# One-hot operands of an edge count, laid out class by class, in a graph network on one core

## The chip, the cores and the metric

The kernel runs on one core of a Trainium2 chip. The metric is the device time of one execution, in microseconds (us). Three runs of the kernel before are shown.

## The reference, cut to what matters

Four graph layers run one after another on 3,125 nodes of 128 values. The same 50,000 edges (`src`, `dst`, sorted by `dst`) serve all four, and each edge has 128 attributes that only the second layer reads.

```python
h = relu(layernorm(x)); x = x + gcn_two_convolutions(h, edges)
h = relu(layernorm(x)); x = x + three_rounds_of_messages(h, edge_attr, edges)
h = relu(layernorm(x)); x = x + attention_over_edges(h, edges)
h = relu(layernorm(x)); x = x + gcn_two_convolutions(h, edges)
```

Two things in it concern this case. The second layer encodes every edge once, `e = layernorm(gelu(edge_attr @ w_edge + b_edge))`. And the first, third and fourth layers sum over edges, which the kernel does by multiplying with the matrix A of edge counts: A[r, s] is the number of edges from node s to node r.

## The kernel before, in words

After the edges are brought into 25 windows of 125 receiving nodes, `encode_and_count` (L783) does two jobs in one software pipeline of 100 steps. One job encodes 500 edges a step, as four tiles of 125. The other counts edges: four steps make one window's block of A, and a step takes six, six, six or eight of the 25 classes of senders (a class is 125 nodes; `FIRST` and `COUNT`, L789; the 26th column is padding). So a step has 6.5 classes on average.

For the count, the tile `cell` holds, for each window and class, up to 128 edges, one to a partition: the sender's row within its class and the receiver's row within its window, plus one, and 0 where there is none. VectorE compares these with the constant `K.number`, which holds 1 to 128 down its rows, the same in each of 38 columns. The two results are one-hots: `oh_s` (L949, first form) and `oh_r` (second form), both of shape [128 edges, 128 rows, 8 classes], so that the rows of one class lie eight bfloat16 values apart. TensorE then multiplies, class by class (L871): `oh_r` of the class is the stationary operand, 125 columns of `oh_s` are the moving one, and the product is the class's 128 x 125 block of counts in `ps_c`.

The order of work is written out by hand. `pipeline(eng, count, stages)` (L759) gives each engine a list of stages with a lead: in round c the engine does each stage for step c + lead, in the order of the list, four rounds to a loop body.

- SP (the queue of transfers, L822): load of raw edges for c + 4 (L832, 256 KB in rows of 512 bytes, waits until the tile was transposed four steps earlier), store of the counts of c - 1 (L843, about 200 KB, waits for `taken`), store of the encoded edges of c - 4 (L837, 512 KB, waits for `low_ready`).
- TensorE (L856): transposes of c + 1 into `ps_in` (L862), bias and linear part of c (L880, L883), transposes back of c - 3 (L892), count of c (L871).
- ScalarE (L900): copy of `ps_in` for c + 1 (L905), GELU of c (L918), high half of the encoded edges of c - 4 (L924), counts of c out of `ps_c` (L911, waits for `counted`).
- GpSimd (L929): the root of the variance of c (L936).
- VectorE (L940): the sender's one-hots for c + 1 (L949, waits until the count of two steps earlier has read the buffer), statistics of c (L956), the receiver's one-hots for c + 1 (L949), moments of c (L964), first half of the normalising of c - 1 (L980), variance of c (L970), second half, and the low half of c - 4 (L989).

Four buffers hold the raw edges, two each of the one-hots, and `ps_c` is single: the count of c waits until ScalarE has taken that of c - 1. Later stages (L1201, L1217, L1699 among them) are not touched.

Of the kernel before, what the change touches and what calls it, by code (L numbers as in the profile page):

```python
# [17 lines left out]
BF16 = mybir.dt.bfloat16  # L18
ALU = mybir.AluOpType
# [4 lines left out]
R = 125  # L24
W = N // R
# [41 lines left out]
def at_least(eng, sem, index):  # L67

    if index.x is not None or index.offset > 0:
        eng.wait_ge(sem, index.value)  # L70
# [404 lines left out]
CLASSES = W  # L475
SPAN = 38
SLABS = TILES // SPAN
CELL = 2 * (CLASSES + 1)
# [280 lines left out]
def pipeline(eng, count, stages):  # L759

    leads = [lead for lead, _ in stages]
    begin, end = 4 - min(leads), count - max(leads)
    rounds = (end - begin) // 4

    def peeled(c):
        for lead, f in stages:
            if 0 <= c + lead < count:
                f(Index(None, offset=c + lead), (c + lead) % 4, Index(None, offset=(c + lead) // 4))  # L770

    for c in range(-max(leads), begin):
        peeled(c)
    with eng.Fori(0, rounds) as i:
        for j in range(4):
            for lead, f in stages:
                first = begin + j + lead
                f(Index(i, 4, first), first % 4, Index(i, 1, first // 4))
    for c in range(begin + 4 * rounds, count - min(leads)):
        peeled(c)  # L780


def encode_and_count(nc, ctx, K, attr, attr_by_window, w_edge, b_edge, edges, cells, a_dram):  # L783
# [5 lines left out]
    FIRST, COUNT = (0, 6, 12, 18), (6, 6, 6, 8)  # L789
    with Part(nc, "encode", ctx) as p:  # L790
        wt, bias = p.sb("wt", [D, D]), p.sb("bias", [1, B, D])
        bias_h, bias_l, ones = p.sb("bias_h", [1, B * D], F32R), p.sb("bias_l", [1, B * D], F32R), p.sb("ones", [1, TILE], F32R)
        two, four = range(2), range(4)
# [6 lines left out]
        var, rstd = [p.sb(f"var{b}", [TILE, B]) for b in two], [p.sb(f"rstd{b}", [TILE, B]) for b in two]  # L800
        power = p.sb("power", [TILE, B])
        cell = p.sb("cell", [128, W, CELL], BF16)
        oh_s, oh_r = ([p.sb(f"{n}{b}", [128, 128, 8], BF16) for b in two] for n in ("oh_s", "oh_r"))
        a_sb = [p.sb(f"a_sb{m}", [128, 8 * R], BF16) for m in four]
        ps_in = [p.ps(f"ps_in{b}", [128, 512]) for b in two]
        ps_lin = [p.ps(f"ps_lin{b}", [128, B, D]) for b in two]
# [1 line left out]
        ps_c = p.ps("ps_c", [128, 2, 512])  # L808
        consts, powered, turned, copied, lin, gelued, moments, rooted, norm_done, back, high_ready, low_ready = (
            p.sem(n) for n in ("consts", "powered", "turned", "copied", "lin", "gelued", "moments",  # L810
                               "rooted", "norm_done", "back", "high_ready", "low_ready"))
        begun, chain, bias_split, cell_in, hot, counted, taken = (
            p.sem(n) for n in ("begun", "chain", "bias_split", "cell_in", "hot", "counted", "taken"))
        raw_in = [p.sem(f"raw_in{m}") for m in four]
        stored = [p.sem(f"stored{m}") for m in four]
        a_out = [p.sem(f"a_out{m}") for m in four]
# [2 lines left out]
        def tiles(t):  # L819
            return t[:, 0:B * TILE].rearrange("p (k l) -> p k l", l=TILE)  # L820
# [34 lines left out]
        @block.tensor  # L855
        def _(pe):  # L856
            def transpose_in(c, m, n):
                b = m % 2
                at_least(pe, raw_in[m], n * 16 + 16)
                at_least(pe, copied, c - 1)  # L860
                for k in range(B):
                    ins = nc.tensor.transpose(tiles(ps_in[b])[:, k, :], raw[m][:, k, :], K.ident[0:TILE, 0:TILE])  # L862
                ins.then_inc(turned, 1)

            def count(c, m, n):
                b = m % 2
                at_least(pe, hot, c * 2 + 2)
                at_least(pe, taken, c)
                per = COUNT[m] // 2
                for k in range(COUNT[m]):  # L870
                    ins = nc.tensor.matmul(ps_c[:, k // per, (k % per) * R:(k % per + 1) * R], oh_r[b][:, :, k], oh_s[b][:, 0:R, k],  # L871
                                           start=(k % per == 0), stop=(k % per == per - 1), skip_group_check=True)
                ins.then_inc(counted, 1)

            def linear(c, m, n):
                b = m % 2
                at_least(pe, copied, c + 1)
                at_least(pe, gelued, c - 1)
                for part in (bias_l, bias_h):
                    nc.tensor.matmul(ps_lin[b][0:TILE, :, :].rearrange("p k d -> p (k d)"), ones[:, :], part[:, :],  # L880
                                     start=part is bias_l, stop=False, skip_group_check=True)
                for k in range(B):
                    ins = nc.tensor.matmul(ps_lin[b][0:TILE, k, :], raw_t[b][:, k, :], wt[:, :], start=False, stop=k == B - 1,  # L883
                                           skip_group_check=True)
                ins.then_inc(lin, 1)

            def transpose_back(c, m, n):
                b = m % 2
                at_least(pe, norm_done, c + 1)
                at_least(pe, low_ready, c - 1)  # L890
                for k in range(B):
                    ins = nc.tensor.transpose(tiles(ps_out[b])[:, k, :], normed[b][:, k, :], K.ident[0:TILE, 0:TILE])  # L892
                ins.then_inc(back, 1)

            pe.wait_ge(consts, 16 * (B + 1))
            pe.wait_ge(bias_split, 3)
            pipeline(pe, STEPS, [(1, transpose_in), (0, linear), (-3, transpose_back), (0, count)])

        @block.scalar
# [39 lines left out]
        @block.vector  # L939
        def _(dve):  # L940
            def one_hots(k):
                def f(c, m, n):
                    b = m % 2
                    if k == 0:
                        at_least(dve, counted, c - 1)
                    oh, rows = ((oh_s, R), (oh_r, 128))[k]
                    at_k = k * (CLASSES + 1) + FIRST[m]
                    spot = cell[:, bass.ds(n.value, 1), at_k:at_k + COUNT[m]].to_broadcast([128, rows, COUNT[m]])
                    nc.vector.tensor_tensor(oh[b][:, 0:rows, 0:COUNT[m]], K.number[:, 0:rows, 0:COUNT[m]], spot, ALU.is_equal).then_inc(hot, 1)  # L949
                return f  # L950

            def take_stats(c, m, n):
                b = m % 2
                at_least(dve, gelued, c + 1)
                for k in range(B):
                    ins = nc.vector.bn_stats(stats[b][:, k, :], act_out[m][:, k, :])  # L956
                ins.then_inc(chain, 1)

            def take_moments(c, m, n):
                b = m % 2  # L960
                at_least(dve, chain, c * 2 + 1)
                dve.sem_inc(begun, 1)
                for k in range(B):
                    ins = nc.vector.bn_aggr(mv[m][:, k, :], stats[b][:, k, :])  # L964
                ins.then_inc(chain, 1)

            def take_variance(c, m, n):
                b = m % 2
                at_least(dve, chain, c * 2 + 2)
                nc.vector.tensor_scalar(var[b][:, :], mv[m][:, :, 1:2].rearrange("p b c -> p (b c)"), LN_EPS, None,  # L970
                                        ALU.add).then_inc(moments, 1)

            def normalise(half):
                def f(c, m, n):
                    b = m % 2
                    if half == 0:
                        at_least(dve, rooted, c + 1)
                        at_least(dve, back, c - 1)
                    for k in range(half * B // 2, (half + 1) * B // 2):
                        ins = nc.vector.tensor_scalar(normed[b][:, k, :], act_out[m][:, k, :], mv[m][:, k, 0:1],  # L980
                                                      rstd[b][:, k:k + 1], ALU.subtract, ALU.mult)
                    if half:
                        ins.then_inc(norm_done, 1)
                return f

            def take_low(c, m, n):
                b = m % 2
                at_least(dve, high_ready, c + 1)
                nc.vector.tensor_tensor(both[m][:, 1, :, :], tiles(ps_out[b]), both[m][:, 0, :, :].bitcast(F32), ALU.subtract).then_inc(low_ready, 1)  # L989
            flat = bias[:, :, :].rearrange("p k d -> p (k d)")  # L990
            dve.wait_ge(consts, 16 * (B + 1))
            nc.vector.tensor_copy(ones[:, :], K.ones[0:1, 0:TILE]).then_inc(bias_split, 1)
            nc.vector.tensor_copy(bias_h[:, :], flat).then_inc(bias_split, 1)
            dve.wait_ge(bias_split, 2)
            nc.vector.tensor_tensor(bias_l[:, :], flat, bias_h[:, :].bitcast(F32), ALU.subtract).then_inc(bias_split, 1)
            dve.wait_ge(cell_in, 16)
            pipeline(dve, STEPS, [(1, one_hots(0)), (0, take_stats), (1, one_hots(1)), (0, take_moments), (-1, normalise(0)),
                                  (0, take_variance), (-1, normalise(1)), (-4, take_low)])

# [1142 lines left out]
```

## Time and profile before

| | |
|---|---|
| runs shown | 3710.06 us median of three (3709.07 to 3712.97) |
| profiled execution | 3707.1 us, of which the span of the core 3705.4 us |
| granted TensorE clock, mean over the span | 0.919 |
| busy over the span | TensorE 3177.4 us (86%), VectorE 2359.1 (64%), ScalarE 1824.3 (49%), GpSimd 1391.6 (38%) |
| the stage that the diff touches | from about 295 to 766 us of the span |

The views of a profile are read as follows. PE is TensorE's matmuls, PEld its weight loads, DVE VectorE, ACT ScalarE, POOL GpSimd, SP the engine that only issues transfers. Times in a timeline are us from the start of the span; a duration over several instructions ("x6") runs from the first start to the last end, and the ends of matmuls are modelled, so that the next start is the better mark. What stands in brackets is idle time before the instruction and what ended it. PEclk is the share of TensorE's full clock of 2.4 GHz that was granted, 1.00 or 0.50 at any moment. The DMA share is a mean over 16 engines.

### The profile page before, as it was taken

The page shows a single profiled execution, that of the slowest core. Times are in us where ns is not written, and L with a number is a line of the kernel's source. Part 1 is how long each engine was busy: PE and PEld are TensorE (multiplying, and loading weights), DVE is VectorE, ACT ScalarE, POOL GpSimd, SP SyncE. Part 2 cuts the span into 40 slices and gives each one's busy share as a digit, 9 for nine tenths or more (in the row PEclk, how much of TensorE's full clock was granted, in tenths as well). Part 3 has the DMA queues.
Part 4 walks back from the last instruction along what each step waited for, and adds up shares of the span by engine and source line. Part 5 has one row for each costly group of instructions (what it writes and reads, how often), then busy time and mean ns, then how long its engine had stood idle before and what let it go on. Part 6 is the DMA issues. An engine that isn't in the chain of part 4 may idle for free. (4 is left out here: it accounts for less than half of the span.)

```text
span 3705.4 us, 94613 instructions
## 1 busy us (share of the span) xinstructions
PE 3177.4 (86%) x24240; PEld 2868.2 (77%) x24240; DVE 2359.1 (64%) x6776; ACT 1824.3 (49%) x4447; POOL 1391.6 (38%) x1398
## 2 busy tenths in 40 slices
PE   0627999949897999999799999979999993698987
PEld 0325777738674999999599999959999992697766
DVE  4765888852446666666566666656666666896453
ACT  1233555525305666666466666646666661574000
POOL 0001222200003777776277777627777761000000
PEclk9557999969998999999899999989999996899989
DMA  0003666638443777776377777637777771220534
GB/s 28 1 2 125 217 216 216 214 112 293 173 158 103 216 215 214 214 215 194 102 216 215 214 215 214 196 101 216 214 215 214 214 197 38 88 87 27 185 127 150
DMA packets 462665, 608.49 MB, mean 164 GB/s; under 512 B 52804, under 2 KB 402943, under 8 KB 462459
## 3 DMA queue, kind: packets, MB, share of 16 engines
q1 hardware_dynamic: 398712, 422.13, 36.8%
q0 software_dynamic: 60128, 164.13, 16.5%
q10 hardware_dynamic: 3744, 21.28, 1.4%
q8 instruction: 36, 0.59, 0.1%
q14 instruction: 45, 0.37, 0.0%
HBM read 503.18 MB, written 104.16 MB: 164 GB/s over the span
## 5 line engine op out<-in xcount | busy, mean ns | idle before, releaser
L1677 POOL DMA_INDIRECT l_msg_got<-send_rows,l_msg_idx x1248 | 1239.1, 993 | 525.0 <-issue 469.8
L1821 ACT ACTIVATE l_msg_hid_t<-l_msg_ps,l_b 128x256 f32<-128x256 f32 x1248 | 522.8, 469 | 608.5 <-PE l_msg_ps L1770 608.5
L1779 PE MATMUL l_msg_ps<-l_w,l_msg_hid_t 128*128 128x128 f32 x4992 | 658.3, 274 | 0.0
L1779 PEld LDWEIGHTS l_msg_ps<-l_w,l_msg_hid_t 128*128 128x128 f32 x4992 | 609.9, 191 | 0.0
L1764 PE MATMUL l_msg_ps<-l_msg_edge,l_we_h 128*128 128x256 f32 x2496 | 598.8, 302 | 0.0
L1718 DVE TENSOR_TENSOR l_agg<-l_agg,l_msg_ps_a 125x256 f32 x627 | 264.0, 421 | 308.9 <-issue 308.9
L1217 PE MATMUL l_spread_ps<-l_spread_parts,l_spread_at 125*125 125x384 bf16 x2500 | 433.3, 332 | 28.1 <-DMA l_spread_at<-a_cols 22.0
L1705 DVE TENSOR_TENSOR l_msg_msg_b<-l_msg_ps,l_b 128x256 f32<-128x256 f32 x624 | 264.9, 425 | 300.7 <-PE l_msg_ps L1779 299.7
L1764 PEld LDWEIGHTS l_msg_ps<-l_msg_edge,l_we_h 128*128 128x128 f32 x2496 | 429.4, 190 | 0.0
L1217 PEld LDWEIGHTS l_spread_ps<-l_spread_parts,l_spread_at 125*125 125x125 bf16 x2500 | 342.4, 140 | 96.5 <-DMA l_spread_at<-a_cols 22.6
L1758 PE MATMUL l_msg_ps<-ident,l_msg_got 128*128 128x128 f32 x2496 | 376.4, 274 | 38.9 <-DMA l_msg_got<-send_rows,l_msg_idx 38.8
L1770 PE MATMUL l_msg_ps<-l_msg_oh_t,l_msg_near 125*128 125x256 f32 x2496 | 398.7, 282 | 0.0
L1812 ACT CAST l_msg_near<-l_recv_hl 125x512 fp32r x624 | 387.1, 620 | 2.9 <-issue 1.2
L1764 PE MATMUL l_msg_ps<-l_msg_edge,l_we_l 128*128 128x256 f32 x1248 | 351.1, 281 | 0.0
L1770 PEld LDWEIGHTS l_msg_ps<-l_msg_oh_t,l_msg_near 125*128 125x128 f32 x2496 | 341.1, 189 | 0.0
L1758 PEld LDWEIGHTS l_msg_ps<-ident,l_msg_got 128*128 128x128 f32 x2496 | 288.4, 141 | 42.2 <-DMA l_msg_got<-send_rows,l_msg_idx 42.2
L1788 PE MATMUL l_msg_ps_a<-l_msg_msg,l_msg_oh 128*128 128x256 f32 x1254 | 303.2, 324 | 5.7 <-DVE l_msg_msg L1710 4.9
L1710 DVE SCALAR_TENSOR_TENSOR l_msg_msg<-l_msg_msg_b,l_msg_msg 128x256 fp32r<-128x256 f32 x624 | 262.3, 420 | 3.4 <-ACT l_msg_msg L1827 3.3
L1827 ACT ACTIVATE l_msg_msg<-l_msg_msg_b 128x256 fp32r<-128x256 f32 x624 | 259.6, 416 | 6.7 <-DVE l_msg_msg_b L1705 6.7
L1699 DVE TENSOR_TENSOR l_msg_oh<-iota_f,rel 128x256 fp32r<-128x256 f32 x624 | 260.7, 418 | 0.0
L1764 PEld LDWEIGHTS l_msg_ps<-l_msg_edge,l_we_l 128*128 128x128 f32 x1248 | 238.2, 191 | 0.0
L936 POOL TENSOR_TENSOR encode_rstd<-encode_var,encode_power 125x4 f32<-125x4 f32 x100 | 103.5, 1035 | 356.7 <-DVE encode_var L970 356.7
(334 smaller groups left out, 4830.0 us busy)
## 6 DMA issues: line engine op xcount, KB each, us to landing
l_msg_edge<-edges SPq DMA_DIRECT2D x624, 256.0 KB
l_spread_at<-a_cols SPq DMA_DIRECT2D x75, 800.0 KB, 4.3
edges<-encode_both SPq DMA_DIRECT2D x100, 500.0 KB, 6.3
l_msg_rel_b<-rel_rows SPq DMA_DIRECT2D x624, 64.0 KB
encode_raw<-in_edge_attr SPq DMA_DIRECT2D x100, 250.0 KB
a_cols<-l_spread_at ACTq DMA_DIRECT2D x25, 800.0 KB
l_msg_got<-send_rows,l_msg_idx POOLq DMA_INDIRECT x1248
l_spread_a<-a_rows SPq DMA_DIRECT2D x25, 782.0 KB
```

The lines of the kernel that those rows point to most:

```text
L1217: ins = nc.tensor.matmul(ps[b][0:R, 0:3 * D], at_sb[m][0:R, s, 0:R], parts[:, s, :, :].rearrange("p c d -> p (c d)"), start=(s == 0), stop ...
L1677: pool.indirect_dma_start(got[m][:, h, :], None, p_dram, bass.IndirectOffsetOnAxis(ap=idx[m][:, h:h + 1], axis=0)).then_inc(gathered[m], 16)
L1705: nc.vector.tensor_tensor(msg_b[q][:, :, :], ps2[q][:, :, 0:D], M.b2[:, :].unsqueeze(1).to_broadcast([128, 2, D]), ALU.add).then_inc(biase ...
L1710: nc.vector.scalar_tensor_tensor(out=msg[q][:, :, 1, :], in0=msg_b[q][:, :, :], scalar=0.0, in1=msg[q][:, :, 0, :].bitcast(F32), op0=ALU.m ...
L1718: nc.vector.tensor_tensor(total, total, ps_a[q][0:R, 0:2 * D], ALU.add).then_inc(banked, 1)
L1758: ins = nc.tensor.matmul(ps1[q][:, c, h * 128:(h + 1) * 128], got[m][:, h, c * 128:(c + 1) * 128], K.ident[:, :], is_transpose=True, start ...
L1764: nc.tensor.matmul(out, weights[:, cols], edge[m][:, part, :], start=False, stop=False, skip_group_check=True)
L1770: ins = nc.tensor.matmul(out, near[q][:, part, cols], oh_t[q][0:R, :], start=False, stop=(c == 1 and part == 0), skip_group_check=True)
L1779: ins = nc.tensor.matmul(ps2[q][:, h, 0:D], hid_t[q][:, c, h * 128:(h + 1) * 128], M.w2[:, c, :], start=(c == 0), stop=(c == 1))
L1788: ins = nc.tensor.matmul(ps_a[q][:, 0:2 * D], oh[m][:, h, :], msg[q][:, h, :, :].rearrange("p c d -> p (c d)"), start=(h == 0), stop=(h == 1))
L1812: nc.scalar.copy(near[q][:, :, :], M.recv_hl[:, bass.ds(w, 1), :, :].rearrange("p a c h -> p (a c) h")).then_inc(near_ready, 1)
L1821: ins = nc.scalar.activation(hid_t[q][:, c, :], ps1[q][:, c, :], ACT.Relu, bias=M.b1[:, c:c + 1])
```

## The change

The one-hot tiles become [128 edges, 8 classes, 64 pairs, 2]: the 128 rows of one class now lie side by side, and both matmul operands are read as plain rows. For the comparison, a tile `lanes` holds 1 to 128 side by side, and a tile `spots` holds every value of `cell` twice in a row, so that the innermost two elements of all three operands of the comparison are neighbours. The sender's one-hots are made 128 rows long instead of 125. The two new tiles are filled once by VectorE, ahead of the pipeline, and a new semaphore `spread` is waited for.

```diff
-        oh_s, oh_r = ([p.sb(f"{n}{b}", [128, 128, 8], BF16) for b in two] for n in ("oh_s", "oh_r"))
+        spots, lanes = p.sb("spots", [128, W, CELL, 2], BF16), p.sb("lanes", [128, 64, 2], BF16)
+        oh_s, oh_r = ([p.sb(f"{n}{b}", [128, 8, 64, 2], BF16) for b in two] for n in ("oh_s", "oh_r"))
...
-                    ins = nc.tensor.matmul(ps_c[:, k // per, (k % per) * R:(k % per + 1) * R], oh_r[b][:, :, k], oh_s[b][:, 0:R, k],
+                    ins = nc.tensor.matmul(ps_c[:, k // per, (k % per) * R:(k % per + 1) * R],
+                                           oh_r[b][:, k, :, :].rearrange("p l t -> p (l t)"),
+                                           oh_s[b][:, k, :, :].rearrange("p l t -> p (l t)")[:, 0:R],
                                            start=(k % per == 0), stop=(k % per == per - 1), skip_group_check=True)
...
-                    oh, rows = ((oh_s, R), (oh_r, 128))[k]
-                    at_k = k * (CLASSES + 1) + FIRST[m]
-                    spot = cell[:, bass.ds(n.value, 1), at_k:at_k + COUNT[m]].to_broadcast([128, rows, COUNT[m]])
-                    nc.vector.tensor_tensor(oh[b][:, 0:rows, 0:COUNT[m]], K.number[:, 0:rows, 0:COUNT[m]], spot, ALU.is_equal).then_inc(hot, 1)
+                    oh, at_k, classes = (oh_s, oh_r)[k], k * (CLASSES + 1) + FIRST[m], COUNT[m]
+                    spot = spots[:, bass.ds(n.value, 1), at_k:at_k + classes, :].rearrange("p a c t -> p (a c) t")
+                    nc.vector.tensor_tensor(oh[b][:, 0:classes, :, :], lanes[:, :, :].unsqueeze(1).to_broadcast([128, classes, 64, 2]),
+                                            spot.unsqueeze(2).to_broadcast([128, classes, 64, 2]), ALU.is_equal).then_inc(hot, 1)
...
+            nc.vector.tensor_copy(lanes[:, :, :].rearrange("p l t -> p (l t)"),
+                                  K.number[:, :, 0:1].rearrange("p l a -> p (l a)")).then_inc(spread, 1)
             dve.wait_ge(cell_in, 16)
+            nc.vector.tensor_copy(spots[:, :, :, :].rearrange("p w c t -> p (w c) t"),
+                                  cell[:, :, :].rearrange("p w c -> p (w c)").unsqueeze(2).to_broadcast([128, W * CELL, 2])).then_inc(spread, 1)
+            dve.wait_ge(spread, 2)
```

## Rows read from the trace of the kernel before

**Rows 1.** Busy time by stretch: us, busy and instructions by engine, PEclk, DMA share, GB/s.

```profile
302.00:326.00 24.00, 22.30 (x84) 16.52 (x85) 9.19 (x43) 9.11 (x16) 3.28 (x3) 0.50 0.36 107
...
340.00:742.00 402.00, 394.18 (x2212) 288.32 (x2211) 342.99 (x1450) 223.70 (x453) 93.18 (x91) 0.93 0.63 216
```

**Rows 2.** Groups of instructions by form, 290 to 770 us.

```profile
L871 PE MATMUL encode_ps_c<-encode_oh_s,encode_oh_r 128*128 128x125 bf16 x650 | 164.0, 404 | 0.0
...
L949 DVE TENSOR_TENSOR encode_oh_r<-number,encode_cell 128x768 bf16<-128x768 bf16 x75 | 40.6, 542 | 0.0
...
L949 DVE TENSOR_TENSOR encode_oh_r<-number,encode_cell 128x1024 bf16<-128x1024 bf16 x25 | 16.9, 675 | 0.0
```

**Rows 3.** Waits of the SP queue, 340 to 742 us: total, times, longest.

```profile
SPq L837 <- DVE encode_both L989: 3.0, 8, 0.7
SPq L843 <- ACT encode_a_sb L911: 1.9, 1, 1.9
```

**Rows 4.** Timeline of SP, 652 to 657 us: start, duration, instruction.

```profile
652.12 0.38 SPq L832 DMA_DIRECT2D encode_raw<-in_edge_attr  x1
652.78 2.44 SPq L843 DMA_DIRECT2D a_rows<-encode_a_sb  x1
655.50 0.58 SPq L837 DMA_DIRECT2D edges<-encode_both  x1
```

**Rows 5.** Timeline of SP from the first load of the stage on.

```profile
297.78 11.00 SPq L832 DMA_DIRECT2D encode_raw<-in_edge_attr  x6
311.42 0.38 SPq L843 DMA_DIRECT2D a_rows<-encode_a_sb  x1
...
333.70 0.68 SPq L837 DMA_DIRECT2D edges<-encode_both  x1
...
338.37 0.51 SPq L832 DMA_DIRECT2D encode_raw<-in_edge_attr  x1
```

**Rows 6.** DMA queue, 298 to 314 us: packets, MB, share of 16 engines.

```profile
q1 hardware_dynamic: 3138, 1.68, 35.4%
```

**Rows 7.** One form of the tile raw: min/median/max ns, first and last start.

```profile
L832 SPq DMA_DIRECT2D encode_raw<-in_edge_attr x100: 287/606/2635, 297.8 to 737.3; - x100
```

**Rows 8.** Waits of TensorE for loads, 340 to 742 us.

```profile
PEld encode_ps_in L862 <- DMA encode_raw<-in_edge_attr: 6.0, 13, 0.8
```

**Rows 9.** Timeline of PE, 654 to 658 us.

```profile
654.06 1.52 PE L871 MATMUL encode_ps_c<-encode_oh_s,encode_oh_r 128*128 128x125 bf16 x6
655.39 0.61 PE L862 MATMUL encode_ps_in<-ident,encode_raw 125*128 125x125 f32 x4
...
658.00 1.52 PE L871 MATMUL encode_ps_c<-encode_oh_s,encode_oh_r 128*128 128x125 bf16 x6
```

**Rows 10.** Timeline of PE in a later stage, bf16 operands side by side.

```profile
841.71 0.61 PE L1201 MATMUL l_spread_ps_t<-ident,l_spread_a 128*128 128x128 bf16 x8
842.16 1.47 PE L1217 MATMUL l_spread_ps<-l_spread_parts,l_spread_at 125*125 125x384 bf16 x8
```

**Rows 11.** Timeline of PE, 314 to 326 us, granted clock 0.50.

```profile
314.11 1.55 PE L871 MATMUL encode_ps_c<-encode_oh_s,encode_oh_r 128*128 128x125 bf16 x6
...
319.43 1.54 PE L871 MATMUL encode_ps_c<-encode_oh_s,encode_oh_r 128*128 128x125 bf16 x6
...
324.74 1.04 PE L892 MATMUL encode_ps_out<-ident,encode_normed 125*128 125x125 f32 x4
325.57 0.64 PE L871 MATMUL encode_ps_c<-encode_oh_s,encode_oh_r 128*128 128x125 bf16 x2
```

**Rows 12.** Timeline of DVE at the start of the stage.

```profile
309.68 0.87 DVE L956 BATCH_NORM_STATS2 encode_stats<-encode_act_out 125x6 f32<-125x128 f32 x4 [8.80 <-ACT encode_act_out L918]
```

**Rows 13.** A float32 two-operand VectorE group of the page.

```profile
L1699 DVE TENSOR_TENSOR l_msg_oh<-iota_f,rel 128x256 fp32r<-128x256 f32 x624 | 260.7, 418 | 0.0
```

**Rows 14.** Timeline of DVE at the end of the stage.

```profile
748.09 0.87 DVE L956 BATCH_NORM_STATS2 encode_stats<-encode_act_out 125x6 f32<-125x128 f32 x4 [0.63 <-ACT encode_act_out L918]
...
751.60 0.87 DVE L956 BATCH_NORM_STATS2 encode_stats<-encode_act_out 125x6 f32<-125x128 f32 x4
```

More of the change, by code:

```diff
@@ L811, in encode_and_count @@
                                "rooted", "norm_done", "back", "high_ready", "low_ready"))
-        begun, chain, bias_split, cell_in, hot, counted, taken = (
-            p.sem(n) for n in ("begun", "chain", "bias_split", "cell_in", "hot", "counted", "taken"))
+        begun, chain, bias_split, cell_in, hot, counted, taken, spread = (
+            p.sem(n) for n in ("begun", "chain", "bias_split", "cell_in", "hot", "counted", "taken", "spread"))
         raw_in = [p.sem(f"raw_in{m}") for m in four]
```

## The prediction

> **What bounds the kernel now.** The changed code runs in one stage of the profile, from about 295 to 766 us, so I read that stage alone, in four views. First the busy time by stretch [rows 1]: from 340 to 742 us TensorE is busy 394.18 of 402.00 us and VectorE 342.99. Taken alone, this says that TensorE sets the pace. The groups by form [rows 2] add that the count (L871, 650 matmuls, 404 ns each) is TensorE's largest entry, and these are the operands that the change lays out anew.
>
> The other views say something else. The waits of the SP queue [rows 3] come to 3.0 + 1.9 = 4.9 us in 402: when SP reaches a transfer, what it waits for is nearly always there already. The reader should see in its timeline [rows 4] that SP goes from load (L832) to counts store (L843) to edges store (L837) without rest, and that the counts store alone keeps SP for 2.44 us. In the opening of the stage the same instruction takes 0.38 [rows 5]. So SP stands in a queue that is full. Six loads at the start are issued back to back over 11.00 us [rows 5], and while little but loads is under way, 1.68 MB move in 16 us, 105 GB/s, at a 35.4% share of 16 engines [rows 6]. A load of 500 rows of 512 B is 256 KB, hence about 2.4 us, on the equivalent of 35% of the engines: my estimate is that a load occupies five or six engines and leaves the others idle. Then the mean share of 0.63 in the steady stretch [rows 1] does not mean a third in hand: the engines that carry the loads are full.
>
> The pace follows. The eleventh load (c = 10) is issued at 338.37 [rows 5], the hundredth (c = 99) at 737.3 [rows 7]: 398.9 / 89 = **4.48 us a step**. TensorE needs less. A six-class step at full clock goes from count to count in 658.00 - 654.06 = 3.94 us, 1.33 of it the count (655.39 - 654.06) [rows 9], 0.222 per matmul. With 6.5 matmuls on average the step is 2.61 + 1.44 = 4.05. The rest is eaten by stretches at half clock (mean 0.93 [rows 1]), and by waits for loads: 6.0 us in 13 times [rows 8]. VectorE needs 342.99 / 402.00 x 4.48 = 3.82. So SP's queue is ahead of both as a bound, and TensorE's busy share hides that its instructions stretch between two others.
>
> **The change, part by part.**
>
> *Count matmuls.* Both operands are now side by side. Bf16 operands that lie so in a later stage go at (842.16 - 841.71) / 8 = 0.056 us each [rows 10], against 0.222 here. Per step 6.5 x 0.166 = 1.08 us leave TensorE: its step becomes 2.61 + 0.36 = 2.97. Bounds: 0.056 and 0.222 (nothing gained); I take 0.056, as columns, type and shape are those of that row. In the steady stretch this is worth nothing, since transfers cover it: the loads still come every 4.48 us, and TensorE stands idle for 1.5. What is late next is the same load. At most the 4.9 us of SP's own waits [rows 3] could go; I take 1 of them, since the queue behind those waits is seldom empty.
>
> *Opening.* Here transfers do not yet bind. SP issues the first edges store at 333.70 [rows 5], once VectorE has split step 0 (L989). It does that four steps late, behind the statistics of step 4, and these stand behind the linear part (L883) of step 4. TensorE gets there at the lower clock level (0.50 [rows 1], 1.2 GHz), without idle. Four counts (6 + 6 + 6 + 8 = 26 matmuls) stand before it. At 1.2 GHz I take twice 0.056, so they cost 26 x 0.112 = 2.9 instead of 26 x 0.222 = 5.8: 2.9 us at most. If the clock still rises at the same time of day, the steps pulled ahead run at the lower level, so part is lost: I take 2 us, bounds 0 and 2.9. From there on the full queue only starts that much sooner and everything after it moves with it.
>
> *One-hots.* The sender's grows from 750 to 768 and from 1000 to 1024 elements. The slope between the forms is (675 - 542) / 256 = 0.52 ns an element [rows 2], so 9 to 13 ns a step: VectorE 3.83, hidden under 4.48. The pattern of pairs, with one pair read 64 times, is not in the trace. Bounds: as now, or the price of a float32 operation, (418 - 143) / 256 = 1.07 ns an element [rows 13], with the fixed 143 ns from 542 - 768 x 0.52. I take the former, the nearer row, as the innermost run stays of step one. The other end is a rival.
>
> *New work at the start.* Two copies on VectorE (128 and 2,600 elements) and a wait on them. At 1.07 ns an element they are 0.3 + 2.9 us at most, and the one-hots behind them come later by as much. VectorE is idle for 8.80 us before 309.68 [rows 12], and the first count needs them only near that time: nothing. Without that cover it would be 3 us.
>
> *End.* From 748.09 to 751.60 VectorE goes on without a wait, and the normalising and the split of the last steps follow on it [rows 14]. The last counts stand beside this chain: 0; at most 14 matmuls x 0.166 = 2.3 us.
>
> Other queues are untouched: SP's, POOL's and ScalarE's instructions stay as they are, and no transfer changes. **Sum:** 1 + 2 = 3 us less (0 to 10 with every upper bound). The profiled execution has 3707.1 us, of which the span is 3705.4; it lies 3 us below the median of the runs, 3710.06, so I set the sum against the median: **3707 us**. About 0.2% (7.4 us) is what a measurement of this kernel can tell from no change.
>
> **The rivals.**
>
> *TensorE was the bound* (chance 0.06). Then the step falls to the next engine, VectorE's 3.83: (4.48 - 3.83) x 89 = 58 us, with the opening 3649. For it: 98% busy, and the costliest group is cut to a quarter. Against: SP hardly ever waits [rows 3] and TensorE does wait for loads [rows 8]. The page "Advanced Engine Details and Errata" of the Trainium skill (section "SBUF Cachelines") says that accesses that each go to another 16-byte line pay a penalty. By that rule the count gets cheaper, as 0.222 against 0.056 agrees, and if that alone decided it the time would be this rival's.
>
> *The pairs lose the packed rate* (0.05): slower. Place: the two one-hots of every step on VectorE. At 1.07 ns they cost 0.97 instead of 0.54 us (768 elements) and 1.24 instead of 0.68 (1024): on average 0.92 us more a step for both. VectorE's round becomes 4.75, over 4.48 by 0.27: +24 us on 89 steps, 3 back in the opening, **3731**. It decides as soon as a one-hot costs 0.33 us more than now; below that the transfers still cover it. Against: the innermost two elements lie side by side in all three operands.
>
> *The clock stays low* (0.04): slower. TensorE will be idle a third of each step, and it is in this stage that the granted clock falls now and again. At 0.50 a step without the back transposes took 319.43 - 314.11 = 5.32, and these took 0.83 [rows 11]; with 6.5 x 0.112 for the count instead of 1.33 that is 5.55 us. Were it so all along, 1.07 x 89 = +95 us, about 3802. It decides only if (1 - f) / 2.97 + f / 5.55 falls below 1 / 4.48, that is at f = 0.73 of the time, a mean granted clock of 0.63; the stage has 0.93. The page "TensorE: Matmul & The Clock Gate" (section "Part 1: The HAM clock gate") of the Trainium skill states that throttled is the default and activity releases it. By that rule more idle time in a step means more time at half clock; the rows speak on both sides, as the opening ran at 0.50 although TensorE was busy for 22.30 of its 24.00 us, and the steady stretch held 0.93 while it waited for loads now and then.
>
> *The stride was not the price* (0.03): then 0.222 stays and the time is 3710.
>
> **How the numbers follow.** The forecast has 0.82. Its own range is 3700 to 3712 (every bound of the sum, and the spread of the runs shown, 3709.07 to 3712.97). The rivals at 3649, 3731 and 3802 make 0.15 together and may be left out; a clock that falls partly, or a one-hot a little over its cover, adds some us on top, so the range is 3700 to 3715. Faster by over 0.2%: the first rival and the upper end of the forecast's gains, 0.06 + 0.05 = 0.11. Slower: 0.05 + 0.04 = 0.09. Within: 0.80.
>
> **What would show it.** Right: the loads still issued every 4.48 us; the counts store still keeping SP for more than 2 us; the count at 0.06 us a matmul, with TensorE's idle time before the transposes of L862 grown from 6 us to some hundred, put down to the load; the first edges store near 332 us. Wrong: a load interval below 4.4 us, long SP waits on ScalarE or VectorE, a one-hot over 0.87 us, or a mean clock under 0.7 in the stage.

## The result and the profile after

The changed kernel takes **3701.22 us** (median of 8 runs, 3698.37 to 3702.57). The kernel before, beside it on the same chip, takes 3709.57 us (8 runs, 3702.82 to 3716.32). The ratio is 0.9977, 95% interval 0.9966 to 0.9988: 8.35 us less in the medians, 4.5 to 12.6 by the interval. That is inside the range of 3700 to 3715 and a little more than the 0.2% set as the border of "same", to which the prediction gave a chance of 0.11; the interval has both cases in it. The profiled execution spans 3700.0 us (before 3705.4) at a mean granted clock of 0.912.

Line numbers after are one to three higher than before. First the busy time by stretch, columns as in [rows 1]:

```profile
302.00:326.00 24.00, 19.50 (x128) 14.89 (x128) 15.95 (x74) 13.72 (x26) 5.36 (x5) 0.82 0.39 120
326.00:340.00 14.00, 13.96 (x75) 11.38 (x76) 11.52 (x49) 6.46 (x14) 3.10 (x3) 0.63 0.58 197
340.00:742.00 402.00, 331.62 (x2199) 259.45 (x2199) 340.61 (x1439) 226.01 (x450) 92.09 (x90) 0.87 0.63 216
```

In the steady stretch TensorE's busy time falls from 394.18 to 331.62 us, its clock from 0.93 to 0.87, and the DMA share stays at 0.63. From 302 to 326 us the clock is 0.82 instead of 0.50, and from 326 to 340 us it is down to 0.63, where before it had risen to 1.00. The groups by form, against [rows 2], with the new copies:

```profile
L863 PE MATMUL encode_ps_in<-ident,encode_raw 125*128 125x125 f32 x400 | 72.7, 311 | 156.6 <-DMA encode_raw<-in_edge_attr 156.2
L872 PE MATMUL encode_ps_c<-encode_oh_s,encode_oh_r 128*128 128x125 bf16 x650 | 63.8, 247 | 0.0
...
L951 DVE TENSOR_TENSOR encode_oh_r<-encode_lanes,encode_spots 128x768 bf16<-128x768 bf16 x75 | 40.6, 541 | 0.0
L951 DVE TENSOR_TENSOR encode_oh_s<-encode_lanes,encode_spots 128x1024 bf16<-128x1024 bf16 x25 | 17.0, 679 | 0.0
...
L1003 DVE COPY encode_spots<-encode_cell 128x2600 bf16<-128x2600 bf16 x1 | 1.5, 1495 | 0.0
L1000 DVE COPY encode_lanes<-number 128x128 bf16<-128x128 bf16 x1 | 0.3, 267 | 0.0
```

The 650 counts take 63.8 us instead of 164.0. The receiver's one-hots take 541 ns (before 542). Most of the 156.2 us that TensorE stands idle before the transposes were there before: 95 of them lie ahead of the first two sets of transposes of the stage, and before the change the same group has 96.4 in all. What the change added stands in the waits for the load from 340 to 735 us, here of the matmuls and of the weight loads (the two overlap and are not added up):

```profile
PE encode_ps_in L863 <- DMA encode_raw<-in_edge_attr: 61.1, 64, 1.4
...
PEld encode_ps_in L863 <- DMA encode_raw<-in_edge_attr: 53.2, 51, 1.5
```

Before, the same stretch has 1.6 and 5.6 us (the 6.0 of [rows 8] go up to 742 us). All in all TensorE is idle for 402.00 - 331.62 = 70 us of the steady stretch, 0.8 us a step.

The issues of the loads, against [rows 7], and the waits of SP between 340 and 735 us, against [rows 3]:

```profile
L833 SPq DMA_DIRECT2D encode_raw<-in_edge_attr x100: 285/600/2795, 298.0 to 730.5; - x100
```

```profile
SPq L838 <- DVE encode_both L992: 5.4, 5, 2.6
```

The eleventh load goes out at 330.19, the hundredth at 730.5: 400.3 / 89 = 4.50 us a step, before 4.48. SP waits 5.4 us in 395. Its queue is as full as before; its timeline from the first load on, against [rows 4, 5]:

```profile
297.98 11.16 SPq L833 DMA_DIRECT2D encode_raw<-in_edge_attr  x6
311.11 0.55 SPq L844 DMA_DIRECT2D a_rows<-encode_a_sb  x1
...
325.92 0.68 SPq L838 DMA_DIRECT2D edges<-encode_both  x1
...
330.19 0.50 SPq L833 DMA_DIRECT2D encode_raw<-in_edge_attr  x1
...
640.62 0.77 SPq L833 DMA_DIRECT2D encode_raw<-in_edge_attr  x1
641.57 2.50 SPq L844 DMA_DIRECT2D a_rows<-encode_a_sb  x1
644.25 0.56 SPq L838 DMA_DIRECT2D edges<-encode_both  x1
```

The counts store still keeps SP for 2.50 us, but the first edges store goes out at 325.92 instead of 333.70. TensorE in the opening, against [rows 9, 11]:

```profile
307.33 2.07 PE L886 MATMUL encode_ps_lin<-encode_wt,encode_raw_t 128*125 128x128 f32 x8
309.20 0.84 PE L872 MATMUL encode_ps_c<-encode_oh_s,encode_oh_r 128*128 128x125 bf16 x6
309.82 0.93 PE L863 MATMUL encode_ps_in<-ident,encode_raw 125*128 125x125 f32 x4
...
311.34 1.14 PE L886 MATMUL encode_ps_lin<-encode_wt,encode_raw_t 128*125 128x128 f32 x8
312.32 0.49 PE L872 MATMUL encode_ps_c<-encode_oh_s,encode_oh_r 128*128 128x125 bf16 x6
312.65 0.60 PE L863 MATMUL encode_ps_in<-ident,encode_raw 125*128 125x125 f32 x4
```

Six counts take 0.62 us at the half clock (309.20 to 309.82, 0.103 each) and 0.33 at the full one (312.32 to 312.65, 0.055 each). The linear part shows the rise between them: 2.07 us for eight matmuls, then 1.14.

The stage from its first load to the next stage's first instruction took 468.8 us before and 462.7 after, and 6.1 us of it fall so:

```
                                      before   after   change
first load to first edges store, us     35.9    27.9     -8.0
first edges store to load c = 10         4.7     4.3     -0.4
89 steps                               398.9   400.3     +1.4
last load to the next stage             29.2    30.1     +0.9
```

So in the profiled execution the gain is in the opening alone. Since that is four times the 2 us of the prediction, two questions went to the chip: is the queue of loads really what bounds the steady stretch, and what made the opening so much shorter?

### The profile page after: what moved, and what is told of

It is laid out like the page before. It is cut to its first block and busy times, and to the rows that moved or that the text cites. A ratio compares the mean times of both kernels' runs of the same rounds, so it can differ in the third digit from the quotient of the medians.

```text
span 3700.0 us, 94615 instructions
## 1 busy us (share of the span) xinstructions
PE 3104.5 (84%) x24240; PEld 2835.9 (77%) x24240; DVE 2360.0 (64%) x6778; ACT 1828.3 (49%) x4447; POOL 1391.2 (38%) x1398
```

## The experiments

Theory A is the prediction's: SP's queue, filled by loads on part of the engines, bounds the steady stretch. Theory B is its first rival: an engine bounds it.

**Loads over more engines (e1 on the kernel before, e2 on the changed one).** Only the load is cut, 112 partitions and 13:

```diff
-                    sp.dma_start(raw[m][:, :, :], table[bass.ds((c * ROWS).value, ROWS), :].rearrange("(k l) d -> l k d", l=TILE)).then_inc(raw_in[m], 16)
+                    rows = table[bass.ds((c * ROWS).value, ROWS), :].rearrange("(k l) d -> l k d", l=TILE)
+                    for a, z in ((0, 112), (112, TILE)):
+                        sp.dma_start(raw[m][a:z, :, :], rows[a:z, :, :]).then_inc(raw_in[m], 16)
...
-                at_least(pe, raw_in[m], n * 16 + 16)
+                at_least(pe, raw_in[m], n * 32 + 32)
```

> The kernel before, but each load of raw edges (L832) is issued as two, partitions 0 to 111 and 112 to 124. Theory A (the SP queue sets the pace, because a load occupies only five or six of 16 transfer engines): the interval between loads falls from 4.48 us to TensorE's own 4.05 at full clock, 4.1 to 4.35 with its stretches at half clock, so 12 to 38 us less than before, 3672 to 3698. The counts store no longer keeps SP for over 2 us. Theory B (TensorE set the pace before): no change, 3710.

> The changed kernel with the same two loads in place of one. Theory A: the transfers no longer hide what the change took from TensorE, and the step falls to VectorE's 3.83 us: (4.48 - 3.83) x 89 = 58 us less than the changed kernel, 3643, up to 3660 if the clock falls more often. Theory B (TensorE set the pace before, and the lower granted clock after the change, 0.87 against 0.93, took the gain back): no change against the changed kernel, 3701.

e1: 3694.07 us (4 runs, 3689.52 to 3698.60), ratio 0.9954 (0.9938 to 0.9969). e2: **3632.03 us** (4 runs, 3630.72 to 3639.16), ratio 0.9797 (0.9782 to 0.9812); the kernel before beside them 3707.60 (15 runs). The stretch 300 to 305 us of e1, in which little but loads is under way:

```profile
300.00:305.00 5.00, 3.68 (x12) 2.35 (x13) 1.02 (x3) 2.04 (x3) 0.00 (x0) 0.50 0.83 221
```

The loads now take a DMA share of 0.83 and move 221 GB/s; before, the same 5 us have 0.35 and 106, as [rows 6] do. The counts store, which kept SP for more than 2 us, takes 0.38 in e1's steady stretch:

```profile
503.60 0.38 SPq L845 DMA_DIRECT2D a_rows<-encode_a_sb  x1
```

The waits of SP in e1 and then in e2 (340 to 650 us), and the busy time of the same stretch of e2:

```profile
SPq L839 <- DVE encode_both L991: 99.0, 72, 2.4
```

```profile
SPq L840 <- DVE encode_both L994: 63.2, 83, 0.9
```

```profile
340.00:650.00 310.00, 264.41 (x2039) 203.44 (x2037) 310.00 (x1335) 205.54 (x416) 85.67 (x83) 1.00 0.82 260
```

With the loads spread, SP waits for VectorE's split in nearly every step, which it hardly did before. The load interval falls to 4.34 us in e1, where TensorE comes next (busy for 302.20 of the 310.00 us, with counts of 0.222 us), and to 3.74 in e2, where VectorE is busy for all 310.00 of 310.00 us. Theory A holds: the queue hid both. The same change of counts that is worth 8.35 us behind the full queue is worth 3694.07 - 3632.03 = 62 us in front of a free one, about what the prediction's first rival gave it.

The Trainium skill, page "DMA: Bandwidth & Descriptors" (section "Why a DMA increments its semaphore by 16 and not by 1"), states that a DMA uses the largest number of engines up to 16 that divides the size of the slowest dimension on both of its sides; worked out from this rule, as an estimate, that is 5 for 125 partitions, 16 for 112 and 13 for 13. The shares of the stretch from 300 to 305 us agree with it in size: 0.35 before, beside 5 of 16 (0.31), and 0.83 in e1.

**A clock raised ahead of the stage (e3, kernel before).** 34 matmuls with 512 columns go ahead of the pipeline; the counts stay strided.

```diff
+            rows = K.number[:, 0:14, :].rearrange("p l a -> p (l a)")
+            for _ in range(34):
+                nc.tensor.matmul(ps_out[0][:, :], rows[:, 0:128], rows[:, 0:512], start=True, stop=True)
             pe.wait_ge(consts, 16 * (B + 1))
```

> The kernel before with 34 matmuls of 128 x 512 added in front of the stage, in time in which TensorE waits for the first load; their product is overwritten. Theory A (the 8 us came in the opening, because the clock rose near 310 us and not at 326): with the clock up at the opening, the steps there take about 4.0 us as later ones do, the first edges store is issued near 327 us instead of 333.7, and the time is 5 to 8 us less than before, 3702 to 3705. Rival (the opening got faster by the cheaper counts themselves): the count is unchanged here, so at most 1 us less, 3709 to 3710.

3705.04 us (11 runs, 3699.51 to 3707.53), ratio 0.9988 (0.9979 to 0.9997). Its opening by stretch:

```profile
297.00:302.00 5.00, 5.00 (x23) 2.17 (x22) 2.62 (x6) 0.00 (x0) 0.00 (x0) 0.92 0.21 59
302.00:326.00 24.00, 22.93 (x128) 16.47 (x125) 14.38 (x70) 12.51 (x24) 4.46 (x5) 0.93 0.39 119
```

The clock first rises at 297.8 us, its mean is 0.92 and 0.93 in the two stretches, and the first edges store comes 29.1 us after the first load instead of 35.9. So a raised clock alone, without a cheaper count, shortens the opening by 6.8 us. In the traces the stage, counted as above, is 5.3 us shorter (463.5 instead of 468.8). In the medians the raised clock is worth 2.6 us, less than the 5 to 8 expected; the interval, 1.1 to 7.8, reaches into them.

**Each value once instead of twice (e4, changed kernel).**

```diff
-                    spot = spots[:, bass.ds(n.value, 1), at_k:at_k + classes, :].rearrange("p a c t -> p (a c) t")
-                    nc.vector.tensor_tensor(oh[b][:, 0:classes, :, :], lanes[:, :, :].unsqueeze(1).to_broadcast([128, classes, 64, 2]),
-                                            spot.unsqueeze(2).to_broadcast([128, classes, 64, 2]), ALU.is_equal).then_inc(hot, 1)
+                    spot = cell[:, bass.ds(n.value, 1), at_k:at_k + classes].rearrange("p a c -> p (a c)")
+                    nc.vector.tensor_tensor(oh[b][:, 0:classes, :, :].rearrange("p c l t -> p c (l t)"),
+                                            lanes[:, :, :].rearrange("p l t -> p (l t)").unsqueeze(1).to_broadcast([128, classes, 128]),
+                                            spot.unsqueeze(2).to_broadcast([128, classes, 128]), ALU.is_equal).then_inc(hot, 1)
```

> The changed kernel, but the comparison reads each row number from the cell tile as one value repeated 128 times, not as a pair repeated 64 times. Theory A (the pair is what keeps VectorE at two elements a cycle): the one-hots cost 0.97 and 1.24 us, VectorE's round 4.75, over the transfers' 4.48, so 24 us more than the changed kernel, 3725. Rival (a repeated value is read at the packed rate as well): 0.54 and 0.68 as now, 3701.

3741.17 us (4 runs, 3735.57 to 3745.38), ratio 1.0084 (1.0069 to 1.0100): 40 us over the changed kernel, more than the 24 expected. The receiver's one-hots and the steady stretch:

```profile
L951 DVE TENSOR_TENSOR encode_oh_r<-encode_lanes,encode_cell 128x768 bf16<-128x768 bf16 x75 | 71.2, 949 | 0.0
...
L951 DVE TENSOR_TENSOR encode_oh_r<-encode_lanes,encode_cell 128x1024 bf16<-128x1024 bf16 x24 | 29.1, 1213 | 0.0
```

```profile
340.00:742.00 402.00, 325.89 (x2080) 257.34 (x2079) 388.99 (x1353) 209.70 (x425) 86.72 (x84) 0.83 0.60 203
```

The one-hot takes 949 ns against 541; the load interval is 4.78 us, VectorE's own pace (the prediction's second rival had 0.97 us and 4.75). So the row number written twice is what keeps the rate, and without it the change is slower than the kernel before. Of the 38.3 us between the two traced spans, 25.4 lie in the 89 steps, near the 24 expected, 7.1 in the rest of the stage and 5.8 behind it, where no code differs.

The Trainium skill, page "Vector Engine (DVE) Microarchitecture Reference" (section "5.1 Performance modes — why throughput varies by op and dtype"), states that a two-source operation on two-byte operands gives two results a cycle where every operand's innermost step is one and its innermost run longer than one, and one result where one element is read over and over. The trace agrees by its slopes between the two forms: (674 - 541) / 256 = 0.52 ns an element with the pair (674 is the receiver's 1024-element form after the change), and (1213 - 949) / 256 = 1.03 without it.

**Which operand's stride is the price (e5, e6, changed kernel).** One of the two one-hot tiles goes back to the old layout: in e5 the receiver's (the weights), in e6 the sender's (the columns that stream past). The edit of e5; e6 does the same with `oh_s[b][:, 0:R, k]`:

```diff
+        oh_r = [p.sb(f"oh_r_old{b}", [128, 128, 8], BF16) for b in two]
...
-                                           oh_r[b][:, k, :, :].rearrange("p l t -> p (l t)"),
+                                           oh_r[b][:, :, k],
...
+                    if k == 1:
+                        at_k = k * (CLASSES + 1) + FIRST[m]
+                        rows = (R, 128)[k]
+                        spot = cell[:, bass.ds(n.value, 1), at_k:at_k + COUNT[m]].to_broadcast([128, rows, COUNT[m]])
+                        nc.vector.tensor_tensor(oh_r[b][:, 0:rows, 0:COUNT[m]], K.number[:, 0:rows, 0:COUNT[m]], spot, ALU.is_equal).then_inc(hot, 1)
+                        return
```

> The changed kernel with only the moving operand (the sender's one-hots) side by side; the receiver's keep the old layout, eight values apart. If reading the moving operand in steps of 16 bytes is what made a matmul take 0.222 us, it falls to near 0.06 here; if it is loading the stationary one, it stays near 0.22; if both count, it lies between. The whole changes by nothing that one look can tell from the changed kernel, as the loads' interval stays 4.5 us.

> The counterpart: only the stationary operand (the receiver's one-hots) side by side, the moving one eight values apart. Near 0.22 us a matmul if the moving operand sets the price, near 0.06 if the stationary one does.

One execution each: 3698.53 and 3707.42 us, the kernel before beside them 3705.25. The count's groups of e5, then of e6:

```profile
L873 PE MATMUL encode_ps_c<-encode_oh_s,encode_oh_r_old 128*128 128x125 bf16 x650 | 66.3, 251 | 0.0
```

```profile
L873 PE MATMUL encode_ps_c<-encode_oh_s_old,encode_oh_r 128*128 128x125 bf16 x650 | 161.7, 400 | 0.0
```

From start to start a count takes 0.062 us in e5 and 0.223 in e6, where the changed kernel has 0.055 and the kernel before 0.227. Nearly all of the price sits in the streamed operand. But e6 gave something that neither theory had: its clock rose at 311.0 us and its first edges store came 30.4 us after the first load, with counts as dear as before.

**Is the early rise the change's? (e9, e10, e11, e12, e13, e14.)** e9 and e10 repeat the kernel before and the changed one, e11 and e13 repeat e6. e12 has both one-hots and the counts in their old layout, and only adds the two tiles and the two start copies, read by nobody (the new one-hot tiles have a place too and are not used); e14 is e12 again, timed. Beside the lines of the change that fill `lanes` and `spots`, its edit is

```diff
+        spots, lanes = p.sb("spots", [128, W, CELL, 2], BF16), p.sb("lanes", [128, 64, 2], BF16)
+        oh_s, oh_r = ([p.sb(f"{n}{b}", [128, 8, 64, 2], BF16) for b in two] for n in ("oh_s", "oh_r"))
+        oh_s = [p.sb(f"oh_s_old{b}", [128, 128, 8], BF16) for b in two]
+        oh_r = [p.sb(f"oh_r_old{b}", [128, 128, 8], BF16) for b in two]
```

> The kernel before once more, for the opening alone. If the late rise of the clock belongs to this kernel, the first edges store is again issued about 36 us after the first load and the stretch from 302 to 326 us again has a granted clock near 0.5. If it was chance, it is issued anywhere from 28 us on, and the 8 us of the opening are no property of the change.

> The changed kernel once more, for the opening alone. If the early rise of the clock belongs to the change, the first edges store is again issued about 28 us after the first load; if it was chance, later, up to 36. The interval of the loads afterwards is 4.5 us either way.

> The kernel with only the stationary operand side by side, once more. Its matmuls still take 0.222 us, and yet its clock rose at 311 us, as the changed kernel's does. If the way the weights lie raises the clock, it rises before 320 us again; if that look was chance, it can rise near 325 us, as in the kernel before.

> The kernel before with the two new tiles and their copies added and nothing read from them: both operands in the old layout. If the layout of an operand is what raises the clock early, it rises near 325 us here and the first edges store comes about 36 us after the first load; if the copies or the places of the tiles do it, before 320 us and 28 to 31 us.

> The stationary operand alone side by side, a third look, to tell habit from chance: before 320 us again, or near 325.

> This is the kernel before with the two tiles and the two start copies of the change added and read by nobody: counts and one-hots stay in their old layout. In the one look at it (e12) the granted clock rose at 316.3 us and the first edges store came 32.4 us after the first load, in the two looks at the kernel before at 325.9 and 327.1 us and after 35.9 us. If something in the copies or the tiles' places sets the earlier rise: again before 320 us, 32 to 33 us, and the median about 3.5 us under the kernel before (ratio 0.9991); then some 3.5 us of the change's 8.35 have nothing to do with the counts. If the rise differs by chance from profile to profile: the rise can be near 326 us with 36 us, and the median equals the kernel before within 1 to 2 us (the copies themselves take 1.8 us of VectorE ahead of the first one-hots).

One execution each: e9 3705.07, e10 3700.13, e11 3707.81, e12 3704.71, e13 3704.50 us. e14: 3712.51 us (12 runs, 3702.05 to 3720.47), the kernel before beside it 3709.07 (17 runs, 3702.47 to 3717.41), ratio 1.0009 (0.9998 to 1.0021). From every trace, the time at which the granted clock first rises in the stage, the opening from the first load to the first edges store, the load interval, and one count from start to start:

```
                      clock rises  opening  load interval  one count
                          us          us         us           us
before                  325.9        35.9       4.482        0.227
e9  before again        327.1        35.9       4.486        0.227
e1  loads spread        324.6        33.5       4.342        0.227
e11 weights new         316.5        32.4       4.491        0.223
e13 weights new         316.4        32.3       4.490        0.223
e12 copies only         316.3        32.4       4.504        0.227
e6  weights new         311.0        30.4       4.485        0.223
e14 copies only         310.9        30.5       4.489        0.227
e3  clock raised        297.8        29.1       4.495        0.227
e10 after again         318.9        30.5       4.476        0.055
after                   310.5        27.9       4.498        0.055
e5  columns new         310.4        27.9       4.477        0.062
e2  after, loads spread 308.0        25.5       3.741        0.054
e4  value once          311.3        31.4       4.783        0.055
```

The opening by stretch of e9, and then of e14:

```profile
302.00:326.00 24.00, 22.21 (x84) 16.48 (x85) 9.10 (x43) 9.12 (x16) 3.27 (x3) 0.50 0.36 107
```

```profile
302.00:326.00 24.00, 22.15 (x115) 16.22 (x116) 13.78 (x63) 11.63 (x21) 4.30 (x4) 0.81 0.39 119
```

TensorE is busy for the same 22 us of 24 in both, with counts at the same price; at 0.81 it gets through 115 matmuls, at 0.50 through 84. With dear counts and whole loads, the opening follows the rise: 35.9 us at 325.9, 32.4 at 316.3, 30.5 at 310.9, that is 0.36 us for each us. Put against this line, e10's 30.5 us at 318.9 is 2.8 us below it (35.9 - 7.0 x 0.36 = 33.4), and the 27.9 us at 310.5 are 2.5 below (30.4). So, by this line through single traces, the gain in the opening has two parts: **2.5 to 2.8 us from the cheaper counts, and 2.6 to 5.5 from a rise that came earlier.** The whole stage, counted as above, takes 468.8 and 468.2 us in the two traces of the kernel before, 464.0 to 467.8 in the five with the copies and dear counts (e6, e11, e12, e13, e14), and 461.7 to 462.7 in the three with cheap counts, whole loads and every value twice (after, e5, e10).

Where the earlier rise comes from was not settled. In the traces of the kernel before and of e1 it comes at 324.6 to 327.1, in the ten with the added tiles and copies at 308.0 to 318.9, e12 and e14 among them, in which nothing reads them. That speaks for the copies or the tiles' places and against the counts. But e14 is no faster in 12 runs, and the ratio of 0.9991 that was expected if the copies made the rise lies outside its interval: in the medians the copies alone bring nothing. What its one trace shows in the opening is not what its median shows, and that trace is its fastest execution. Also the same program rises at 316.3 us in one execution and at 310.9 in another. The rise varies between executions, then; each set of runs has a trace of one execution, so the rise in the others, and with it the share of the earlier rise in the 8.35 us of the medians, is not known.

## Why the prediction was right or wrong

*SP's queue bounds the steady stretch, 4.48 us a step:* right. 4.50 after the change, 4.34 and 3.74 when the loads are spread.

*Count matmuls at 0.056 instead of 0.222 us, worth nothing here:* right in the price, 0.055, and 0.103 at the half clock, for which 0.112 was taken, and right in that the loads cover it. TensorE's waits for loads did grow, but its idle time is 0.8 us a step and not 1.5, while its clock went down to 0.87. The 1 us taken for the steady steps was a loss of 1.4 in the trace of after and a gain of 0.6 in e10.

*One-hots as before, start copies hidden, end at nothing:* right within a microsecond. 541 and 679 ns; the copies take 0.3 and 1.5 us (at most 0.3 and 2.9 were allowed); the end grew by 0.9 us.

*The opening, 2 us, at most 2.9:* **the term that was mis-sized.** It measured 8.0 us in the trace of after and 5.4 in e10; the first edges store went out at 325.92 us and not near 332. Its working was nearly right for what it covered: at the same time of the rise the cheaper counts give 2.5 to 2.8 by the line above. Its premise failed: "If the clock still rises at the same time of day". It rose 15 and 7 us earlier. The upper bound of 2.9 rested on that premise too, so it was no bound; an opening at a mean clock of 0.93, which e3 made, was 6.8 us shorter without any cheaper count.

*The sum, 3 us:* 8.35 in the medians, 4.5 to 12.6 by the interval. The traced stage got 6.1 us shorter (after) and 6.5 (e10 against e9), which lies in that interval. What comes behind the stage, which no run edits, takes 2936.6 to 2945.2 us in the fourteen traces (before 2938.8, after 2939.4): single executions differ there by as much as the change is worth. So the traces show about 6 us, and whether the 2 us more of the medians are the change's is not shown. That the time came out within the range is partly luck: the opening passed its bound of 2.9, and the room for it came from the bounds of two other terms that came to about nothing, 4.9 us for SP's waits and 2.3 for the end.

One thing stays open. The kernel before scatters over 13 to 15 us (three sets of 8, 15 and 17 runs), the changed kernel over 4.2 (8 runs). In both a run's time falls as its mean granted clock goes up, by 2.5 us for 0.001 in the set of 17 and by 0.7 in the changed kernel, but that clock is a mean over the whole span and does not say where the time is lost. A raised clock in the opening, with counts as dear as before, goes with a scatter of 8.0 (e3, 11 runs); the kernels with other bounds scatter over 8.4 (e2) and 9.8 (e4) in four runs. The cause was not found.

*The rivals.* TensorE as the bound: wrong here, since the queue stood in front of it. With the streamed operand the runs agree with the rule on 16-byte lines that the prediction took from the Trainium skill, page "Advanced Engine Details and Errata" (section "SBUF Cachelines"): 0.223 us a count in e6; with the weights the penalty is hardly seen, 0.062 in e5; and it did not decide the time. The pairs losing their rate: they keep it, and e4 shows the price had they lost it. The clock staying low: it fell from 0.93 to 0.87 in the steady stretch, while more idle time came in, far from the 0.63 at which it would decide, and the interval did not move. The stride not being the price: wrong, e5 and e6.

## What to carry to other kernels

An engine that is busy for 98% of a stretch need not bound it: look at whether the queue that feeds it ever waits, and what a transfer's partition count does to its share of the engines, before making the engine's work cheaper. Here the load's cut into 112 and 13 partitions and the new layout are worth 13.5 and 8.35 us alone and 75.6 together. And a gain of a few us is better read from the stage that was changed, in several traces, than from one pair of whole times: here the stage got 6.1 and 6.5 us shorter, while the untouched part behind it differed by up to 8.6 between traces.

## What was not expected of the hardware

- A count with its streamed operand at 16-byte steps takes nearly the same at both clock levels. Six of them take 1.33 us at 1.00 [rows 9]; at 0.50 the next instructions of the timeline of the kernel before start 1.37 and 1.36 us after the counts of 314.11 and 319.43 [rows 11]:

```profile
315.48 1.01 PE L862 MATMUL encode_ps_in<-ident,encode_raw 125*128 125x125 f32 x4
...
320.79 1.01 PE L862 MATMUL encode_ps_in<-ident,encode_raw 125*128 125x125 f32 x4
```

  With the columns side by side a count follows the clock, 0.055 and 0.103 us.
- The stride in the weights costs almost nothing: 0.062 us a count in e5 against 0.055; the stride in the streamed operand costs 0.168.
- The clock's rise in the opening came at 308.0 to 327.1 us in thirteen traces (e3, with its extra matmuls, aside); one and the same program (e12, e14) rose at 316.3 and at 310.9, so the program alone does not fix it.
